# Local attention: a tile's sums over values as one group on TensorE, not two

### What does this kernel compute?

```python
def local_attention(q, k, v):
    bq = q.reshape(b, h, w, WINDOW, d) * QK_SCALE
    bk, bv = (look_around(bk), look_around(bv))   # own window and the one before
    sim = jnp.einsum('bhwid,bhwjd->bhwij', bq, bk)
    sim = jnp.where(mask, -jnp.finfo(sim.dtype).max, sim)
    attn = jax.nn.softmax(sim, axis=-1)
    out = jnp.einsum('bhwij,bhwjd->bhwid', attn, bv)   # the sums over values
...
x = x + o @ wo
```

### Which lines change?

`weigh` for all four pairs is one stage of lag 4, at the place of the old `weigh(2, 3)`; the one at the end of the step goes. `pT` gets four slots for its two, and ScalarE's copy into it waits until the tile before is summed. To make room, the token-wise layer's weights are allocated from the other side of SBUF and freed ahead of the first local transformer.

```diff
-        pT = sb("pT", [P, 2, 4, P])
+        pT = sb("pT", [P, 4, 4, P])
...
-                            wait_reuse(act, pv_done, (n - skip) * 4 + j, 2)
-                            nc.scalar.activation(pT[:, j % 2, :, :], ...
+                            wait_reuse(act, pv_done, n - skip, 1, 4)
+                            nc.scalar.activation(pT[:, j, :, :], ...
...
-                def weigh(*js):
-                    def stage(n, u):
-                        if js[0] == 0:
-                            pe.wait_ge(v_ready, n + 1)
-                            wait_reuse(pe, oT_low, n - skip, 1)
...
-                        for j in js:
+                def weigh(n, u):
+                    pe.wait_ge(v_ready, n + 1)
+                    wait_reuse(pe, oT_low, n - skip, 1)
...
+                    for j in range(4):
+                        pe.wait_ge(pT_ready, (n - skip) * 4 + j + 1)
...
                     (L_PROJ, project(0, ps_qk[0], q_done)), (L_ATT, scores(0)), (L_LATE, turn_p(2, 3)),
-                    (L_TURN, turn_h), (L_PROJ, project(1, ps_qk[1], k_done)), (L_LATE, weigh(2, 3)),
+                    (L_TURN, turn_h), (L_PROJ, project(1, ps_qk[1], k_done)), (L_LATE, weigh),
                     (L_ATT, scores(1)), (L_PROJ, project(2, ps_hv, v_done)), (L_ATT, turn_p(0, 1)),
-                    (L_LATE, times_wo), (L_QK, turn_qk), (L_ATT, weigh(0, 1))])(pe)
+                    (L_LATE, times_wo), (L_QK, turn_qk)])(pe)
...
-        kan = KanWeights(nc, c, c_memory, of("k_"))      # its tensors on the left side
+        kan = KanWeights(nc, c_kan, c_memory, of("k_"))  # its tensors with side="right"
...
         token_wise_kan(nc, x, ident, kan, consts, None, None, W, inner)
+        c_kan.close()
```

More of the change, by code:

```diff
@@ L164, in __init__ @@
     def __init__(self, nc, c, c_early, w):
-        sb = lambda name, shape, dt=F32: c.enter_context(nc.sbuf_tensor("kan_" + name, shape, dt))
+        sb = lambda name, shape, dt=F32: c.enter_context(nc.sbuf_tensor("kan_" + name, shape, dt, side="right"))
         sb_early = lambda name, shape: c_early.enter_context(nc.sbuf_tensor("kan_" + name, shape, F32))
@@ L1381, in stage @@
                             act.wait_ge(p_turned, (n - skip) * 4 + j + 1)
-                            wait_reuse(act, pv_done, (n - skip) * 4 + j, 2)
-                            nc.scalar.activation(pT[:, j % 2, :, :], ps_p[j % 2][:, :].rearrange("p (j t) -> p j t", j=4),
+                            wait_reuse(act, pv_done, n - skip, 1, 4)
+                            nc.scalar.activation(pT[:, j, :, :], ps_p[j % 2][:, :].rearrange("p (j t) -> p j t", j=4),
                                                  ACT.Identity).then_inc(pT_ready, 1)
@@ L1588, in turn_p @@
                     return stage
-                def weigh(*js):
-                    def stage(n, u):
-                        if js[0] == 0:
-                            pe.wait_ge(v_ready, n + 1)
-                            wait_reuse(pe, oT_low, n - skip, 1)
-                        low, high, _ = key_slots(n)
-                        windows = (n, n) if n == 0 else (n, n - 1) if n % 3 == low else (n - 1, n)
-                        for j in js:
[L1599 to L1608, removed]
+                def weigh(n, u):
+                    pe.wait_ge(v_ready, n + 1)
+                    wait_reuse(pe, oT_low, n - skip, 1)
+                    low, high, _ = key_slots(n)
+                    windows = (n, n) if n == 0 else (n, n - 1) if n % 3 == low else (n - 1, n)
+                    for j in range(4):
+                        pe.wait_ge(pT_ready, (n - skip) * 4 + j + 1)
+                        for slot in range(2):
+                            vs = windows[slot] % 4 if n or slot == 0 else 3
+                            for e in range(2):
+                                hd = 2 * j + e
+                                last = nc.tensor.matmul(ps_o[DL * e:DL * e + DL, j * P:(j + 1) * P],
+                                                        v[:, vs, hd * DL:(hd + 1) * DL], pT[:, j, 2 * e + slot, :],
+                                                        start=(slot == 0), stop=(slot == 1))
+                        last.then_inc(pv_done, 1)
                 def times_wo(n, u):
@@ L2442, in build @@
         k_parts = nc.dram_tensor("k_parts", [NU, CUTS, DF, T], F32).ap()
+        c_kan = c.enter_context(ExitStack())
         c_memory = c.enter_context(ExitStack())
-        kan = KanWeights(nc, c, c_memory, of("k_"))
+        kan = KanWeights(nc, c_kan, c_memory, of("k_"))
         memory = MemoryWeights(nc, c_memory, of("m_"), ident)
```

### Where does the old version spend its time?

How to read it: one execution, slowest core, us unless ns; L and a number is a source line. 1 busy time by engine, 2 the same in 40 slices (tenths; PEclk the granted TensorE clock), 3 DMA queues, 4 the chain that set the end, 5 groups by cost and what they waited for, 6 DMA issues and landing times. The chain is left out here.

```text
span 1835.5 us, 35136 instructions; the slowest of 8 cores (1815.1 to 1835.5 us)
## 1 busy us (share of the span) xinstructions
PE 1531.9 (83%) x12716; PEld 1117.7 (61%) x12716; DVE 1262.7 (69%) x3207; ACT 1012.9 (55%) x2453; POOL 466.7 (25%) x638
## 2 busy tenths in 40 slices
PE   6698984969999699799996986799999976877767
PEld 2376773347888588577875885444444434666557
DVE  4574978448998566599985665288888815854764
ACT  4312421548888555388875542257777743852663
POOL 1262732034444100344440002100000014301410
PEclk9898986768999899899998997879999967988899
DMA  4000001011000100110000002422222102011000
GB/s 118 23 24 1 4 4 41 6 52 35 24 16 6 30 19 7 52 38 23 14 7 28 24 24 83 144 54 66 61 60 72 37 1 80 5 40 62 29 7 15
DMA packets 43052, 66.00 MB, mean 36 GB/s; under 512 B 8426, under 2 KB 26560, under 8 KB 41216
## 3 DMA queue, kind: packets, MB, share of 16 engines
q1 hardware_dynamic: 41472, 62.04, 11.5%
q0 software_dynamic: 288, 0.79, 0.2%
q10 hardware_dynamic: 1120, 0.93, 0.2%
HBM read 52.37 MB, written 8.52 MB: 33 GB/s over the span
## 5 line engine op out<-in xcount | busy, mean ns | idle before, releaser
L2228 DVE TENSOR_REDUCE ah_mpart<-ah_ps_m 128x1 f32<-128x1024 f32 x192 | 228.0, 1216 | 55.1 <-PE ah_ps_m L2268 54.7
L2189 ACT ACTIVATE ah_pm<-ah_ps_s 128x512 f32<-128x512 f32 x384 | 204.6, 597 | 65.5 <-PE ah_ps_s L2286 61.1
L2268 PE MATMUL ah_ps_m<-ah_k_st,ah_q_st 48*128 48x512 f32 x384 | 154.1, 480 | 27.2 <-DVE ah_mpart L2228 15.0
L1314 POOL TENSOR_TENSOR wa_turned<-wa_by_cos,wa_by_sin 128x1024 f32<-128x1024 f32 x43 | 102.2, 2377 | 285.1 <-DVE wa_by_sin L1429 285.1
L1365 ACT ACTIVATE wa_pr<-wa_pr,wa_nmx 128x256 f32<-128x256 f32 x336 | 167.0, 510 | 6.8 <-DVE wa_nmx L1477 5.5
L2286 PEld LDWEIGHTS ah_ps_s<-ah_q_st,ah_k_st 50*128 50x128 f32 x512 | 83.6, 193 | 98.7 <-ACT ah_pm L2189 78.3
L2286 PE MATMUL ah_ps_s<-ah_q_st,ah_k_st 50*128 50x512 f32 (+1 forms) x512 | 139.0, 383 | 5.0 <-issue 2.8
L1306 POOL TENSOR_TENSOR wa_rn<-wa_ssm,consts 128x16 f32<-128x16 f32 x43 | 126.6, 2945 | 3.6
L1383 ACT ACTIVATE wa_pT<-wa_ps_p 128x512 f32<-128x512 f32 x168 | 92.6, 598 | 61.5 <-PE wa_ps_p L1585 61.5
L1471 DVE CUSTOM_DVE_ANT_0 wa_pr<-wa_ps_s,wa_mask 128x256 f32<-128x256 f32 x336 | 121.7, 418 | 4.7 <-PE wa_ps_s L1636 4.6
L1585 PE MATMUL wa_ps_p<-identity,wa_pr 128*128 128x128 f32 x672 | 104.1, 291 | 22.6 <-ACT wa_pr L1374 17.3
(11 more groups left out here) (289 smaller groups left out, 4466.0 us busy)
## 6 DMA issues: line engine op xcount, KB each, us to landing
lw_stage<-in_l_w_dram SPq DMA_DIRECT2D x36, 256.0 KB, 3.7
ah_k_st<-k_parts SPq DMA_DIRECT2D x32, 256.0 KB
lw_stage<-in_l_wqkv_dram SPq DMA_DIRECT2D x24, 256.0 KB, 3.2
wa_table_in<-in_l_table_all_dram SPq DMA_DIRECT2D x32, 128.0 KB
k_parts<-ai_parts SPq DMA_DIRECT2D x16, 256.0 KB
ah_k_st<-k_parts SPq DMA_DIRECT2D x32, 128.0 KB
ah_q_st<-q_parts SPq DMA_DIRECT2D x32, 96.0 KB
late<-inner SPq DMA_DIRECT2D x42, 63.5 KB
```

The source lines that it names most:

```text
L1314: nc.gpsimd.tensor_tensor(turned[:, :, :], by_cos[:, :, :], by_sin[:, :, :], ALU.add).then_inc(sum_done, 1)
L2189: nc.scalar.activation(pm[:, i % RING * COLS:(i % RING + 1) * COLS], ps_s[i % 3][:, :], ACT.Exp, scale=DF ** -0.5).then_inc(p_ready, 1)
L2228: nc.vector.reduce_max(mpart[:, u, i // 2, i % 2:i % 2 + 1], ps_m[i % 2][:, :, :].rearrange("p a k -> p (a k)"), AX_X).then_inc(max_done, 1)
L2268: mm = nc.tensor.matmul(ps_m[i // 2 % 2][:, i % 2, :], q_st[MAX_ROWS, u, t * P:(t + 1) * P].bitcast(F32R), k_st[MAX_ROWS, u, ch * COLS:(ch ...
```

### How long did it take before?

| what | value |
|---|---|
| time, median of 3 runs (lowest to highest) | 1830.69 us (1830.65 to 1843.62) |
| the profiled execution: time, span of the slowest core | 1837.32 us, 1835.5 us |
| spans of the cores | 1815.1 to 1835.5 us |
| mean granted TensorE clock of the cores | 0.894 to 0.919 |
| busy over the span: PE, DVE, ACT, POOL | 83%, 69%, 55%, 25% |
| 440 to 590 us (first phase of local attention): PE, DVE, ACT, POOL busy | 149.36, 137.57, 126.13, 68.11 us of 150 |
| the same: granted clock | 1.00 |
| `weigh` (L1604): MATMUL, LDWEIGHTS | 93.3 us in 1344, 71.8 us in 1344 |

### What happened to the run time?

Run time went up by 0.93%.

| | before | after |
|---|---|---|
| time, median of 6 runs (lowest to highest) | 1833.47 us (1830.36 to 1917.72) | 1851.93 us (1845.71 to 1931.87) |
| ratio after to before | | 1.0093, 95% interval 1.0064 to 1.0123 |
| the profiled execution, spans of the cores | 1815.1 to 1835.5 us | 1831.7 to 1860.8 us |
| all local attention, mean of the 8 cores | 693.0 us | 710.7 us |

The change costs 17 us, 0.9%.

A forecast was written before the change was run, and what follows sets the result against it. TensorE was taken to bound the steady steps of local attention; a 0.6 us delay less 0.44 us slack loses 0.15 us a step, about 6 us over 42 tiles, with no gain at phase ends: 1837 us, range 1819 to 1856.

The forecast's parts named there:

- TensorE sets the pace, it is busy for 149.4 of 150 us: Steady steps of local attention: TensorE bounds them, busy 149.4 of 150 us, with VectorE and ScalarE close behind.
- TensorE gains 0.44 us at the end of the step, the copy of the sums comes 0.6 us late, 0.15 us a step is lost: Steady step: 0.44 us of the 0.6 us delay is slack; 0.15 us lost, about 6 us over 42 tiles.
- Nothing is gained at the ends of the phases, since the early half only fills the wait for the late one: Ends of the local attention phases: moving the early half of the sums over values gains nothing there.
- The rival, ScalarE recovers the 0.6 us while it waits for the query projection and the time is 1812 us: Steady step: 0.6 us recovered within a 1.4 us wait, up to 18 us gained; chance of over 1% faster 0.12.

### Why was the prediction right in its direction and too small?

The main cause: the early half of the sums, 16 matmuls or 1.02 us of TensorE, stood for the most part in time in which TensorE would otherwise wait for the cut of the keys (the low part that VectorE makes of them). The change moves it into the middle of the step, from where ScalarE takes the sums and the values, and leaves the old place empty. With the two groups put back and all else of the change kept, local attention took 694.9 us a core, as before (693.0 and 694.9 us in two executions), instead of 710.7 us. Of the 16.8 us that local attention grew by, 5.4 us are a slower steady step and about 10 us the ends of the phases.

**"TensorE sets the pace, it is busy for 149.4 of 150 us": wrong.** Before the change the pace of a steady step was a ring over ScalarE and VectorE. From a tile's first exponentials ScalarE works without a wait to its copy of the turned keys, 8.4 us; VectorE cuts them and goes on without a wait to the maxima that the next exponentials need, 4.9 us; together 13.3 us. TensorE stood beside the ring, apart from the later steps, where VectorE's mask waits for the scores by 0.2 us. With the change the ring goes through TensorE: the scores, the work up to the end of the longer group, ScalarE's copy of the sums and on to the cut of the keys, for which the next scores wait 1.21 us. With 1.02 us more TensorE work added to the changed kernel in each step, the step took 13.9 us and TensorE waited for no other engine, so TensorE's own work in a step is about 12.9 us (13.9 - 1.02), 0.4 us under the 13.33 of before; its waits for data before the change, 5.0 us in these 150 us, give the same. The Trainium skill, Perfetto Trace Analysis, Identifying the Most-Contended Engine, warns that matmul busy time is not a good measure of how close TensorE is to its roofline, and advises its MFU and the busy share of the weight loads. The trace agrees with the warning: 149.4 of 150 us were busy where TensorE was not the limit. The weight loads were busy for 120.9 of the same 150 us, and for 124.8 us with the added matmuls, where TensorE was the limit, so here their share hardly told the two cases apart.

**"TensorE gains 0.44 us at the end of the step, the copy of the sums comes 0.6 us late, 0.15 us a step is lost": the mechanism was right.** Measured: 13.51 us a step for 13.33, 0.18 us, in the early steps of a long phase, and 0.31 us in the later ones. In the early steps the copy of the sums starts 0.15 us later behind the exponentials than before, in the later ones it waits up to 0.6 us for the group. In these later steps the kernel before needed only 13.20 us, once VectorE had no more low parts of the next weights to make (0.68 us each; the last one stands at 506 us). With the group in the middle the binding way leads through TensorE, where this relief does nothing. Putting the group another 0.9 us later, behind the second scores, made the step 14.42 us, so the place of the group's end binds one to one. But there are two ways from the group back into ScalarE: with the copy of the sums taken out of the wait for the group, the step was still 13.44 us, and in its later steps the copy of the values waited for the value projection, which runs behind the group. In all the slower pace cost 5.4 us in the 24 steps of the two long phases, where 0.15 us a step makes 3.6 us.

**"Nothing is gained at the ends of the phases, since the early half only fills the wait for the late one": this step failed.** Nothing was gained, but about 10 us were lost there: 2.8 us in the two steps around the first attended tiles, 3.5 us in the ends of the long phases, 3.9 us in the two short phases, which are mostly ends. The early half had been work in idle time. Without it TensorE was idle for 2.30 us ahead of the first attended tile's scores (1.06 us before), the granted clock fell from 1.00 to 0.57, and matmuls ran at half speed for most of 4 us. This happened in 11 of 16 cases (8 cores, two long phases), before in none. Where it didn't happen the two steps took only 0.2 us more than before, where it did 1.6 us more or above, so most of the 2.8 us is the clock. With 16 matmuls of no use at the old place the clock fell in none of the 16 cases, the ends of the long phases took 2.2 us less each, and the short phases 3.6 us less together. How the 3.5 us in the ends divide is open: the clock fell there 35 times with the change, but 26 times before too and only 4 times with the useless matmuls, so these took away more falls than the change had added. I had read the steady step alone; the sum lacked the ends.

**The rival, ScalarE recovers the 0.6 us while it waits for the query projection and the time is 1812 us: no.** That wait did fall, from 13.2 to 1.1 us in 150, but ScalarE waited elsewhere instead, 19.6 us for the turned weights where it had been 11.0, and 3.0 us for the summed tile: idle time that isn't on the ring moves and doesn't go.

1837 us was given, 6 us above the 1830.7 us known then, and 1850 us is what the ratio makes of 1833.5, a loss of 17 us. That lies in the range of 1819 to 1856 us, but the range was not reasoned from the ends, which made over half of the loss. What of the loss of 3.9 us in the short phases is clock and what is the late sums was not split either.

### What carries over to other kernels?

Look for the ring that sets a pipeline's pace by the period of an operation that runs once a step, and follow one turn through all engines; a busy share of 99.6% did not find it here. Before moving work off a place where it "waits for nothing", ask what the engine would otherwise wait for there: work in such a place is free up to the length of that wait (here 0.6 of 1.02 us in a steady step), and it can keep TensorE's clock up. Price the ends of each phase apart from its steady steps; here they were a third of a long phase and over half of the loss.

### What was not expected of the hardware?

- 2.3 us of idle TensorE (0.37 us busy in a window of 2) ahead of the first attended tile of the second long phase cost the full clock for most of 4 us, and the two steps took 27.7 to 27.9 us; on three cores of eight in the same phase the clock stayed up behind the same gap, and they took 26.3 us. What decides between the two for one such gap, no run here shows.
- Useless matmuls in that gap made the two steps and the end of a long phase shorter, together by 3.1 and 3.3 us.
- It took 21.5 to 25.2 us from a long phase's first matmul to the first cut, in two executions of one kernel, and the 384 KB of masks landed after 4.5 us (median) in the trace of before and 6.5 us in that of after.
